# Pairs made tile by tile, and the second layer with samples on partitions from step 4 on, in a recommendation tower

**Profile.** The page is one execution under the profiler, slowest core; times in us unless marked ns, Lnnn a source line. Parts: engine busy times, 40 slices in busy tenths (PEclk is TensorE's granted clock), DMA queues, the critical chain, the costliest instruction groups (busy, mean ns, idle before and its releaser), DMA issues.

```text
span 203.4 us, 3433 instructions
## 1 busy us (share of the span) xinstructions
PE 181.4 (89%) x1238; PEld 141.7 (70%) x1238; DVE 123.5 (61%) x203; ACT 97.0 (48%) x348; POOL 134.9 (66%) x144
## 2 busy tenths in 40 slices
PE   0859899999999757999799999989969999999993
PEld 0733254444425337999799879989857999999882
DVE  2275557774648977568968965878567146046225
ACT  3554255444469361757748745946414314123330
POOL 3777777777777877877877777777778777720000
PEclk9999999999999997999999999999999999999999
DMA  5968999999991147912963961711111111100000
GB/s 157 307 217 276 342 338 391 387 335 349 263 367 49 26 119 246 331 35 60 407 246 85 411 218 29 234 25 26 29 26 19 29 26 26 29 13 0 0 3 2
DMA packets 12358, 32.94 MB, mean 162 GB/s; under 512 B 3374, under 2 KB 4758, under 8 KB 11190
## 3 DMA queue, kind: packets, MB, share of 16 engines
q1 hardware_dynamic: 7846, 28.20, 40.1%
q0 software_dynamic: 4352, 4.47, 9.7%
q10 hardware_dynamic: 144, 0.07, 0.1%
HBM read 32.64 MB, written 0.08 MB: 161 GB/s over the span
## 4 chain that ended last, share of the span: by engine, by line
POOL 53%; PE 22%; issue 17%; DMA 3%; DVE 3%; ACT 0%; DVEq 0%
POOL rows L482 53%; PE h_ps L1054 12%; PE h_ps L1087 4%; DMA ids_sb<-in_ids 2%; PE zt_ps L1030 1%; DMA rows<-in_tbl,ids_sb 1%; PE h_ps L1190 1%; PE zt_ps L1087 1%; DVE z L639 1%; DVE kept L602 1%; PE sel_ps L1087 1%; PE sel_ps L1054 1%; PE looked_ps L995 0%; PE looked_ps L1104 0%; PE zt_ps L1044 0%
## 5 line engine op out<-in xcount | busy, mean ns | idle before, releaser
L482 POOL DMA_INDIRECT rows<-in_tbl,ids_sb x136 | 134.1, 986 | 43.7 <-issue 41.1
L1054 PE MATMUL h_ps<-zt_hi,w_hi 128*128 128x256 f32 x168 | 48.0, 286 | 3.0 <-DVE w_lo L743 3.0
L1054 PE MATMUL h_ps<-zt_lo,w_hi 128*128 128x256 f32 x168 | 47.5, 283 | 0.0
L1054 PE MATMUL h_ps<-zt_hi,w_lo 128*128 128x256 f32 x168 | 47.4, 282 | 0.0
L1054 PEld LDWEIGHTS h_ps<-zt_hi,w_hi 128*128 128x128 f32 x168 | 32.3, 192 | 4.5 <-DVE w_lo L743 4.1
L1054 PEld LDWEIGHTS h_ps<-zt_lo,w_hi 128*128 128x128 f32 x168 | 32.4, 193 | 0.3
L1054 PEld LDWEIGHTS h_ps<-zt_hi,w_lo 128*128 128x128 f32 x168 | 32.2, 192 | 0.0
L602 DVE SCALAR_TENSOR_TENSOR kept<-low_spread,const_sb,h_ps 96x512 f32<-96x512 uint8 (+1 forms) x24 | 17.7, 743 | 10.8 <-PE h_ps L964 10.8
L834 ACT ACTIVATE piece<-piece 128x64 f32<-128x64 f32 x100 | 24.0, 245 | 0.0
L662 DVE SCALAR_TENSOR_TENSOR h_lo<-h_ps,h_hi 128x512 fp32r<-128x512 f32 x14 | 9.6, 688 | 21.5 <-ACT h_hi L856 21.5
L790 ACT ACTIVATE onehot<-a_ps 128x512 fp32r<-128x512 f32 x24 | 14.3, 594 | 14.6 <-PE a_ps L955 14.1
(11 more groups left out here) (125 smaller groups left out, 295.9 us busy)
## 6 DMA issues: line engine op xcount, KB each, us to landing
piece<-in_small SPq DMA_DIRECT2D x9, 1024.0 KB, 14.2
piece<-in_stream SPq DMA_DIRECT2D x8, 800.0 KB, 8.0
piece<-in_stream SPq DMA_DIRECT2D x8, 768.0 KB, 7.1
rows<-in_tbl,ids_sb POOLq DMA_INDIRECT x136, 2.4
piece<-in_w SPq DMA_DIRECT2D x2, 768.0 KB, 18.5
low_spread<-low_dram SPq DMA_DIRECT2D x6, 192.0 KB, 6.2
low_spread<-low_dram SPq DMA_DIRECT2D x3, 256.0 KB, 17.9
piece<-in_w SPq DMA_DIRECT2D x1, 512.0 KB
```

The source lines that it names most:

```text
L482: nc.gpsimd.indirect_dma_start(out=rows[:, slot, t, f * D:(f + 1) * D], out_offset=None, in_=tables[f], in_offset=bass.IndirectOffsetOnAxi ...
L1054: last = nc.tensor.matmul(out_ap, lhs[a][:, k, m * P:(m + 1) * P], rhs[b][:, k * NB:(k + 1) * NB], start=(k == 0 and (a, b) == terms[0]), ...
```

**Old kernel.**

- Time, median of 3 runs: 205.32 us (204.84 to 205.35)
- The profiled execution: its time, its span: 205.23 us, 203.4 us
- PE (TensorE matmul) busy: 181.4 us (89%)
- DVE (VectorE) busy: 123.5 us (61%)
- ACT (ScalarE) busy: 97.0 us (48%)
- POOL (GpSimd) busy: 134.9 us (66%)
- Chain that ended last: POOL 53%, PE 22%, issue 17%, DMA 3%, DVE 3%

**Reference program.**

```python
def _L0_rec_ref(x):
    _ROW, _COL = np.triu_indices(39, k=1)
    s = jnp.sum(x, axis=-1)
    return s[:, _ROW] * s[:, _COL]

e = jnp.stack([tbl_0[ids[:, 0]], ..., tbl_38[ids[:, 38]]], axis=1)   # (2048, 39, 64)
z = _L0_rec_ref(e)
h = jnp.concatenate([z, dense_ctx], axis=1)
h = jnp.maximum(h @ W_top1 + b_top1, 0.0)    # 757 x 512
h = jnp.maximum(h @ W_top2 + b_top2, 0.0)    # 512 x 256
y = h @ W_top3                               # 256 x 1
```

**Modification.**

`double` works on one tile, and in every step the doubling and the pairs of tile 0 come ahead of the row sums of tile 1. From step 4 (`ROWS_FROM`) to step 6 the second layer is computed by `by_rows`, with samples on partitions and the 256 outputs in the columns. `rows_out` on VectorE adds the bias, then takes the maximum with 0 and multiplies by the weights of the last layer. The sum over the 256 columns is taken by ScalarE (a copy with an accumulator, in the next step) for steps 4 and 5, and by VectorE for step 6. The one-column product of TensorE is left to steps 0 to 3.

```diff
@@ -73,6 +73,8 @@
 
 SMALL_LOW = 32
 STREAM_LOW = P
+
+ROWS_FROM = 4
 STREAM_ROWS = -(-12500 // STREAM_LOW)
 
 STREAMED = (0, 0, 2, 4)
@@ -310,6 +312,7 @@
         last_h1T_done, last_hi_made, last_lo_made = (sem("last_h1T_done"), sem("last_hi_made"),
                                                      sem("last_lo_made"))
         last_h2_done, last_h2_steps = sem("last_h2_done"), sem("last_h2_steps")
+        rows_added, rows_scaled = sem("rows_added"), sem("rows_scaled")
         h2_done, h2_made, y_done, y_made = sem("h2_done"), sem("h2_made"), sem("y_done"), sem("y_made")
 
         def piece_of(q):
@@ -467,7 +470,7 @@
                     piece_in[slot], 16)
             sp.wait_ge(kept_made, len(turns))
             sp.dma_start(b2_w3_rows, rows_of_2).then_inc(rows_of_2_in, 16)
-            sp.wait_ge(y_made, STEPS - 1 + TT)
+            sp.wait_ge(y_made, ROWS_FROM + TT * (STEPS - ROWS_FROM))
             sp.dma_start(out.rearrange("(p t) o -> p (t o)", t=T), y[:, :]).then_inc(y_out, 16)
             sp.wait_ge(y_out, 16)
 
@@ -622,15 +625,13 @@
                     dve.wait_ge(gathered[slot][t], uses_of(g) * 16)
                     sum_fields(g, slot, t, 0, count)
 
-            def double(g, t=None):
-
-
-                first, count, before = (g * TT, TT, g) if t is None else (g * TT + t, 1, g + t)
-                dve.wait_ge(summed, TT * (g + 1) if t is None else TT * g + 2 * t + 1)
+            def double(g, t):
+
+                at = g * TT + t
+                dve.wait_ge(summed, TT * g + t + 1 if g < STEPS - 1 else TT * g + 2 * t + 1)
                 dve.wait_ge(looked_made, looks_before(g))
-                nc.vector.tensor_copy(s[:, first:first + count, NF:NF + ND],
-                                      s[:, first:first + count, 0:ND]).then_inc(s_doubled, 1)
-                dve.wait_ge(s_doubled, before + 1)
+                nc.vector.tensor_copy(s[:, at:at + 1, NF:NF + ND], s[:, at:at + 1, 0:ND]).then_inc(s_doubled, 1)
+                dve.wait_ge(s_doubled, at + 1)
 
             def pairs(g, slot, t, first=0, last=ND):
 
@@ -682,6 +683,28 @@
                 nc.vector.tensor_reduce(y[:, at:at + 1], h2_rows[:, 1, :], axis=AX.X,
                                         op=ALU.add).then_inc(y_made, 1)
 
+            def rows_out(g, reduce=False):
+
+                dve.wait_ge(h2_done, g + 1)
+                before = TT * (g - ROWS_FROM)
+                if g == ROWS_FROM:
+                    dve.wait_ge(rows_of_2_in, 16)
+                if before:
+                    dve.wait_ge(y_made, ROWS_FROM + before)
+                for t in range(TT):
+                    from_ = sel_ps[:, 0:N2] if g + 2 == STEPS and t else h2_ps[:, t * N2:(t + 1) * N2]
+                    nc.vector.tensor_tensor(h2[:, t, :], from_, b2_w3_rows[:, 0, :], ALU.add).then_inc(rows_added, 1)
+                for t in range(TT):
+                    dve.wait_ge(rows_added, before + t + 1)
+                    nc.vector.scalar_tensor_tensor(out=h2[:, t, :], in0=h2[:, t, :], scalar=0.0,
+                                                   in1=b2_w3_rows[:, 1, :], op0=ALU.max,
+                                                   op1=ALU.mult).then_inc(rows_scaled, 1)
+                if reduce:
+                    for t in range(TT):
+                        dve.wait_ge(rows_scaled, before + t + 1)
+                        at = g * TT + t
+                        nc.vector.tensor_reduce(y[:, at:at + 1], h2[:, t, :], axis=AX.X, op=ALU.add).then_inc(y_made, 1)
+
             def step(g):
 
                 nxt = 1 - g % 2
@@ -698,6 +721,8 @@
                         sum_strip(strip)
 
                 late = g + 2 == STEPS
+                if g > ROWS_FROM:
+                    rows_out(g - 1)
                 if late:
                     h1_low(g, 0)
                     row_sums(g + 1, 0)
@@ -710,10 +735,10 @@
                     for first, last in PAIR_PARTS:
                         pairs(g + 1, nxt, 1, first, last)
                     zt_low_of(1)
+                    rows_out(g, reduce=True)
                     for t in range(TT):
                         last_h1_low(t)
                         if t > 0:
-                            dve.wait_ge(rows_of_2_in, 16)
                             last_y(t - 1)
                     last_y(TT - 1)
                     return
@@ -722,11 +747,12 @@
                     row_sums(g + 1, 0)
                 kept_of(0, 1)
                 h1_low(g, 0)
+                double(g + 1, 0)
+                pairs(g + 1, nxt, 0)
+                kept_of(1, 2)
                 if (g + 1, 1) not in ROW_TURNS.values():
                     row_sums(g + 1, 1)
-                kept_of(1, 2)
-                double(g + 1)
-                pairs(g + 1, nxt, 0)
+                double(g + 1, 1)
                 kept_of(2, 3)
                 pairs(g + 1, nxt, 1)
                 h1_low(g, 1)
@@ -763,9 +789,8 @@
                     row_sums(*ROW_TURNS[n])
                 if n in W1_TURNS:
                     w1_low(n - W1_TURNS[0])
-                if n == PAIRS_TURN:
-                    double(0)
                 if 0 <= n - PAIRS_TURN < TT:
+                    double(0, n - PAIRS_TURN)
                     pairs(0, 0, n - PAIRS_TURN)
                 keep(n, sel_banks[n % SEL_RING])
             zt_low(0, "first", 0)
@@ -871,6 +896,12 @@
                         sum_strip_rows(i, range(row, row + 1))
 
                 late = g + 2 == STEPS
+                if g > ROWS_FROM:
+                    for t in range(TT):
+                        at = (g - 1) * TT + t
+                        act.wait_ge(rows_scaled, at + 1 - ROWS_FROM * TT)
+                        nc.scalar.activation(h2[:, t, :], h2[:, t, :], ACT.Copy,
+                                             accum_out=y[:, at:at + 1]).then_inc(y_made, 1)
                 hots(0, 1)
                 strips_of(0, 4)
                 hots(1, 2)
@@ -889,11 +920,11 @@
                         zt_high(g + 1, nxt, c)
                 if found:
                     copy_looked(0, LANES * min(found, QT), unit_of_step[g] + found)
-                act.wait_ge(h2_done, g + 1)
-                for m in range(M2):
-                    from_ = sel_ps[:, 0:NB] if late and m else h2_ps[:, m * NB:(m + 1) * NB]
-                    nc.scalar.activation(h2[:, m, :], from_, ACT.Relu,
-                                         bias=b2_sb[:, m:m + 1]).then_inc(h2_made, 1)
+                if g < ROWS_FROM:
+                    act.wait_ge(h2_done, g + 1)
+                    for m in range(M2):
+                        nc.scalar.activation(h2[:, m, :], h2_ps[:, m * NB:(m + 1) * NB], ACT.Relu,
+                                             bias=b2_sb[:, m:m + 1]).then_inc(h2_made, 1)
                 if found:
                     numbers = [units[n] for n in range(unit_of_step[g], unit_of_step[g] + found)]
                     lanes = [lane for u, _ in numbers
@@ -909,8 +940,9 @@
                         act.wait_ge(last_h1T_done, t + 1)
                         nc.scalar.activation(h1_slot(h1_hi, t), last_h1T_ps, ACT.Copy).then_inc(
                             last_hi_made, 1)
-                act.wait_ge(y_done, g + 1)
-                nc.scalar.activation(y[:, g * TT:(g + 1) * TT], h2_ps[:, 0:TT], ACT.Copy).then_inc(y_made, 1)
+                if g < ROWS_FROM:
+                    act.wait_ge(y_done, g + 1)
+                    nc.scalar.activation(y[:, g * TT:(g + 1) * TT], h2_ps[:, 0:TT], ACT.Copy).then_inc(y_made, 1)
                 strips_of(3, 4)
 
             coefs(0, COEF_FIRST)
@@ -1063,6 +1095,12 @@
                 if m % 2 and half:
                     last.then_inc(h1_done, 1)
 
+            def second_rows(t, half, apart=False):
+                to = sel_ps[:, 0:N2] if apart and t else h2_ps[:, t * N2:(t + 1) * N2]
+                last = by_rows(to, (h1_hi, h1_lo), (w2_hi, w2_lo), M1, range(2 * half, 2 * half + 2), t)
+                if t == TT - 1 and half:
+                    last.then_inc(h2_done, 1)
+
             def second_layer(m, half, apart=False):
 
                 to = sel_ps[:, 0:NB] if apart and m else h2_ps[:, m * NB:(m + 1) * NB]
@@ -1157,19 +1195,20 @@
                     pe.wait_ge(dense_copied, g + 2)
                     transpose_z(g + 1, nxt, 0, nxt)
                     transpose_z(g + 1, nxt, 1, nxt)
+                second = second_rows if g >= ROWS_FROM else second_layer
                 pe.wait_ge(w2_split, 1)
                 pe.wait_ge(h1_lo_made, 2 * g + 1)
-                second_layer(0, 0)
+                second(0, 0)
                 if late:
-                    second_layer(1, 0, late)
+                    second(1, 0, late)
                     transpose_z_of(0)
                 pe.wait_ge(h1_lo_made, 2 * (g + 1))
-                second_layer(0, 1)
+                second(0, 1)
                 if not late:
                     transpose_z(g + 1, nxt, 2, nxt)
-                    second_layer(1, 0)
```

(18 more changed lines are left out.)

**Predicted.** GpSimd's gathers pace the kernel until about 149 us, TensorE from 153 us to the tail. Gains of 1.5 + 0.87 + 0.96 = 3.3 us take 205.3 to 202.0 us, 8 in 10 between 200.9 and 203.3.

**Effect.** The edit saved 1.1% of the run time.

| | before | after |
|---|---|---|
| Median | 205.33 us (204.84 to 206.15, 4 runs) | 203.24 us (202.65 to 204.42, 4 runs) |
| Ratio | | 0.9886, interval 0.9844 to 0.9927 |
| The profiled execution: time, span | 205.23 us, 203.4 us | 204.42 us, 202.5 us |

The change gains about 2.1 us; 3.3 us were forecast. Ratios leave out executions in a slower state (over 1.5% above the fastest of the same kernel), of which there were four of twelve with the new order alone, its profiled one among them, and one or two at most of each other kernel. The profiled execution of after is the slowest of its four, so its trace shows a late case.

What follows compares the result with a forecast made beforehand.

Steps and rivals of the forecast that it cites:

- The one-column matmuls: Matrix products with the 256x1 weights on TensorE's chain, 0.87 us in step 4 and 0.96 us in step 5, would go.
- The added work of VectorE and ScalarE is hidden: Four operations of about 0.42 us a step fit in waits; six in the tail, 2.7 us, fit in 3.49 us idle.
- The handover at the last gather of step 5: In step 4, a kept product and tile 0's pairs move ahead of the wait for tile 1's gather, saving about 1.5 us.
- GpSimd does not bind again: Step 7's gathers end around 180 us and their sum moves from 185.4 to about 182, so gathers set no new limit.

**Why the prediction had the direction and missed a third of the gain.**

The main cause of the 2.1 us is the removal of the one-column matmuls from TensorE, in steps 4 and 5. With the second layer by rows alone, and the old order of the pairs, the kernel ran at 0.9921 (0.9886 to 0.9955) of the kernel before, 1.6 us. In the traces TensorE's stretch from the transposes of step 5 to the end shrank from 48.4 to 46.6 us; in six traces without these matmuls it is 46.6 to 47.2 us, in three with them 48.4 to 48.9. With the new order alone the kernel ran at 0.9996 (0.9961 to 1.0032): nothing, and at most 0.8 us by the interval. Both together gave 0.989. On top of the layer by rows the order is worth 0.6 us by these ratios, give or take 1.2, so that 1.5 us is left out by the run of the order alone and not by this difference.

- **The one-column matmuls, 0.87 + 0.96 = 1.8 us.** Right: the traces have 1.8 us, and the layer by rows alone measured 1.6.
- **The added work of VectorE and ScalarE is hidden.** Right. In the tail six operations on VectorE went into its idle time, which shrank from 3.49 to 1.52 us ahead of the last low part of tile 0; they took 2.0 us of it where 2.7 were forecast.
- **The handover at the last gather of step 5, 1.5 us.** This step failed. The prediction took it that this gather, summed from 149.20 on, sets when TensorE may start the transposes of step 5, and that what leaves the path between gather and transposes is gained to the end. What leaves was worked out rightly, and in that trace it was there to be had: TensorE's own work takes 7.2 us from the first kept product of step 4 (143.94), so it could have been there at 151.1, 2.0 us ahead of the 153.19 that it had to wait for. Yet the order alone measured 0.0 us. The next three points are what the traces show against it; how they share the missing 1.2 us is not shown.
- **TensorE is not always early.** In the trace of the changed kernel the first kept product was at 146.82, 2.9 us later than before, and 7.2 us later it was 154.0: no wait was left, and none to remove. A kernel with the old order and a late TensorE (147.58) had no wait for the gather either, and needed 7.27 us. Of these 2.9 us 2.0 come from a load near the start, in code that was not changed (TensorE went on at 23.98 instead of 21.97), 0.3 to 0.4 from the new order (the next point), and about 0.5 stay unexplained. The prediction took the wait of one trace for that of every run. How many runs are late is not known, as each kernel has one or two traces. In the three traces of kernels with both the old order and the old second layer the load let TensorE go on at 21.97 to 22.55 us, and all three wait for the gather (1.4 to 3.0 us); in six traces of the other kernels it was 22.75 to 24.10 and none waits. Whether the late load is chance or comes with the changed program was not tested.
- **The new order costs something itself, which the prediction put at nothing.** From the first low part of step 0 to the first row sum of step 4 it took 60.3 us in both traces of the changed kernel, and 59.9 to 60.0 in three traces with the old order in these steps: 0.3 to 0.4 us. In the times it doesn't show: with the old order up to step 3 and the new one behind it the ratio was 0.9889, the same.
- **GpSimd does not bind again.** Wrong where TensorE is early. The prediction had looked at the gathers of step 7 only. In the kernel with the new order from step 4 on, whose TensorE was early, the last gather of step 6 was the next wait, with 0.35 us on TensorE, and the transposes of step 6 came 1.3 us earlier than before, not the 2.4 us that the sum needs there. In the kernel before, the last gather of step 6 is issued at 162.99. By an estimate it lands 2.4 us later and the new order needs 1.8 us from there, both as in that run; so the transposes can't start before 167.2, which is 1.6 us ahead of the 168.79 before, and about 0.8 us of the 3.3 can't be had.

That the arrival decides was also tried by moving it. With 16 more matmuls in step 3 (1.9 us) the changed kernel got slower by 1.8 us, the old one by 1.2 us; if the gather had set the handover in both whatever TensorE does, neither would have paid more than 0.3 us. But in the trace of the old kernel TensorE also waited 2.89 us in step 3 and ran the added matmuls at half the clock, so its 1.2 us are not a clean measure. What stays open is how often TensorE is early, and how much the order is worth in such a run: leaving out matmuls did not make TensorE early, and single runs have no trace to sort them by. That the forecast came close owes most to the one-column matmuls; the other half of its sum was hardly there.

**What to carry to other kernels.**

A wait that a trace shows is worth at most its distance to the next path behind it. Work out when the waiting engine could have come by its own work alone; here that allowed the whole 1.5 us. Then follow the gain downstream, to the next place where the same pacing engine hands over: here the gather of step 6, which by estimate allows 1.6 us where 2.4 were counted on. Where two engines meet closely, one trace shows one of the cases: where 25 runs of one kernel spread over 2.4 us (204.17 to 206.57), a wait of 2 us in one trace can't be taken for that of all. Work taken off the engine that fills the rest of the span paid here, where no wait took its place.

**What the runs showed of the hardware that was not expected.**

Less work on TensorE can make it no faster. In the changed kernel 18 matmuls at the beginning of step 4 took 2.12 us. With 22 matmuls left out just ahead of them, and two short waits there instead (0.50 and 0.59 us), the granted clock fell from 1.00 to 0.50 (1.2 instead of 2.4 GHz) for some 3 us and the same 18 took 3.59 us. The waits (1.1 us) and the slower matmuls (1.5 us) are the 2.6 us that were saved. The kernel before with the same matmuls left out had its clock at 0.60 from 138 to 140 us and at 0.50 behind, and was no faster (ratio 1.0031, 1.0003 to 1.0058). The rows of the chain, with the work left out and without that:

```profile
141.34 3.59 PE h_ps L1088 x18
```

```profile
143.57 2.12 PE h_ps L1086 x18
```

The Trainium skill, "TensorE: Matmul & The Clock Gate", Part 1, says that half the clock is the default and that activity releases the throttle. By that rule the waits put in the place of work are what brought the clock down, and the traces agree: in this stretch the clock was 1.00 in the changed kernel with its matmuls in place, and it fell in both kernels that lacked them. It also fell in the old kernel with 16 matmuls added, behind a wait of 2.89 us.

The beginning also varied more than expected: the same loads in the same order let TensorE go on at 21.97 us in the kernel before and at 23.98 in the changed one, and one gather took 4.27 us to land instead of 2.47.
